# Second step of part two: square-layer work placed around the output projection, and three quarters of GpSimd products placed behind the x3 norm

## The diff under test

TensorE's second step gets a function of its own. All four products of the layer m now come ahead of the output projection (before: two ahead, two behind), then the columns 0 and 1 of the layer n, each as one chain over its four inputs; column 2 stands ahead of `mlp_out` and column 3 behind it. A second ring has the order of the PSUM banks for it. ScalarE's order follows. In the third step (`mlp` = 2) the projection moves behind the second product of m (`o_at` 1) and the transposes of h behind the fourth (`h_at` 3). GpSimd's products of quarters 1 to 3 of group 2 wait for the x3 norm of group 1, where before only quarter 3 did, and VectorE makes that norm ahead of the first half's sums. `AT_X`, the number of scan instructions ahead of the first step's x3 norm, goes from 58 to 54. Left out of the diff are lines that only rename the wait for a free bank.

```diff
@@ -455,7 +455,11 @@
                      for c in range(HC) for j, n in enumerate("gu")]
                   + [(A2, "n0", 4), (A2, "n1", 5), (A2, "n2", 0), (A2, "n3", 1), (A1, "fo", 3),
                      (A2, "y", 5), (A1, "x3T", 4)])
-        ring2 = Ring(None, [(hand, use) for hand, use, _ in turns2], {use: bank for _, use, bank in turns2})
+        place2 = {use: bank for _, use, bank in turns2}
+        ring2 = Ring(None, [(hand, use) for hand, use, _ in turns2], place2)
+        ring2_second = Ring(None, [(A2, f"{n}{c}") for c in range(HC) for n in "ab"] + [(A2, f"m{c}") for c in range(HC)]
+                            + [(A1, "wo"), (A2, "n0"), (A2, "n1"), (A1, "hT")] + [(A1, f"{n}{c}") for c in range(HC) for n in "gu"]
+                            + [(A2, "n2"), (A1, "fo"), (A2, "n3"), (A2, "y"), (A1, "x3T")], place2)
         y_banks = [ring2.bank("y"), ring2.bank("n0")]
@@ -997,7 +1001,7 @@
                 g.tensor_tensor(hn, h1, st_h[:, 3, :].unsqueeze(2).broadcast_to([P, 4, D]), ALU.mult).then_inc(hn_done, 1)
                 g.tensor_tensor(x2t[h], x2t[h], h1, ALU.add).then_inc(x2_added, 1)
-            def step(scan, mlp, last, h, ahead=None, gated=0):
+            def step(scan, mlp, last, h, ahead=None, gated=0, x3_at=3):
                 if last is not None:
                     for c in range(gated, HC):
                         gate_ab(last, c)
@@ -1010,7 +1014,7 @@
                 if scan is not None:
                     if ahead is None:
                         out_products(scan, h, 0, False)
-                    out_products(scan, h, 1, False)
+                    out_products(scan, h, 1, x3_at == 1)
                     out_products(scan, h, 2, ahead is not None)
                     if ahead is not None:
                         gate_ab(ahead, 0)
@@ -1020,7 +1024,7 @@
             g.wait_ge(scores_kept, 32)
             step(0, None, None, 0)
             step(1, 0, None, 1, 0)
-            step(2, 1, 0, 0, None, 2)
+            step(2, 1, 0, 0, None, 2, 1)
             with g.Fori(0, 2) as i:
                 step(2 * i + 3, 2 * i + 2, 2 * i + 1, 1)
                 step(2 * i + 4, 2 * i + 3, 2 * i + 2, 0)
@@ -1541,8 +1545,12 @@
             pe.wait_ge(n_dve, CREDIT + B * N1.total["dve"])
             pe.wait_ge(g_act, CREDIT + B * len(G.order))
+            def wait_free(use, turn):
+                now, before, ring = turn
+                ring.wait_free(pe, use, now, before)
+
             def transposes2(use, turn, srcs):
-                ring2.wait_free(pe, use, *turn)
+                wait_free(use, turn)
                 bank = ps[:, ring2.bank(use), :]
                 for k, src in enumerate(srcs):
                     last = pe.transpose(bank[:, k * P:(k + 1) * P], src, ident[:, :])
...
@@ -1613,12 +1621,21 @@
                 pe.wait_ge(a2_act, CREDIT + A2.emptied(f"m{k}", t))
                 square_layer("n", k, turn, f_h2, hid_b, a2_ready)
+            def column_n(t, turn, c):
+
+                wait_free(f"n{c}", turn)
+                for k in range(HC):
+                    pe.wait_ge(a2_act, CREDIT + A2.emptied(f"m{k}", t))
+                    last = pe.matmul(ps[:, ring2.bank(f"n{c}"), :], f_h2[:, k, c * P:(c + 1) * P], hid_b[:, k, :],
+                                     start=(k == 0), stop=(k == HC - 1))
+                last.then_inc(a2_ready, 1)
+
             def last_out(t, turn, beside):
                 by_token("y", turn, hid_n, f_w3, a2_act, CREDIT + A2.emptied("n0", t) - 1, beside).then_inc(a2_ready, 1)
             def last_out_halves(t, turn):
-                ring2.wait_free(pe, "y", *turn)
+                wait_free("y", turn)
                 for half in range(2):
                     for j in range(2 * half, 2 * half + 2):
                         for c in range(HC):
...
@@ -1664,16 +1681,34 @@
                     turn_x3(mlp, turn, 1 - h)
                 return now
+            def second_step(before):
+
+                now = {A1: 1, A2: 0}
+                turn = (now, before, ring2_second)
+                gates_ab(0, turn)
+                for k in range(HC):
+                    layer_m(0, turn, k)
+                project_o(1, turn)
+                column_n(0, turn, 0)
+                column_n(0, turn, 1)
+                turn_h(1, turn)
+                gates_gu(1, turn)
+                column_n(0, turn, 2)
+                mlp_out(1, turn)
+                column_n(0, turn, 3)
+                last_out(0, turn, lambda: turn_x3(1, turn, 1))
+                return now
+
             turn_mlp_weights()
             pe.wait_ge(w_scaled, 2)
             pe.wait_ge(late_loaded, 3 * 16)
             now = step(0, None, 1, {})
-            now = step(1, 0, 0, now, 1, 3)
+            now = second_step(now)
+            now = step(2, 1, 1, now, 1, 3)
             with pe.Fori(0, 2) as i:
-                step(2 * i + 2, 2 * i + 1, 1, {A1: 2 * i + 1, A2: 2 * i})
                 step(2 * i + 3, 2 * i + 2, 0, {A1: 2 * i + 2, A2: 2 * i + 1})
-            now = step(6, 5, 1, {A1: 5, A2: 4})
-            now = step(7, 6, 0, now)
+                step(2 * i + 4, 2 * i + 3, 1, {A1: 2 * i + 3, A2: 2 * i + 2})
+            now = step(7, 6, 0, {A1: 6, A2: 5})
             step(None, 7, 1, now)
@@ -1980,13 +2015,39 @@
                 elif more:
                     place_wv(t + 1, 1 - h, q - 2)
-            def step(scanned, mlp, last, done, h, more=True, behind=None):
+            def second_step():
+
+                take_ab(0, 0)
+                take_ab(0, 1)
+                keep_history(1, 1, 3)
+                place_behind(1, 1, 3)
+                take_ab(0, 2)
+                take_ab(0, 3)
+                keep_history(2, 0, 0)
+                place_behind(2, 0, 0)
+                for c in range(HC):
+                    take_m(0, c)
+                square_h(1)
+                take_n(0, 0)
+                take2(A1, "hT", 1, hn_T).then_inc(a1_act, 1)
+                keep_history(2, 0, 1)
+                place_behind(2, 0, 1)
+                take_n(0, 1)
+                for c in range(HC):
+                    take_gu(1, 0, c)
+                keep_history(2, 0, 2)
+                place_behind(2, 0, 2)
+                take_n(0, 2)
+                keep_history(2, 0, 3)
+                take_n(0, 3)
+                apply_x3(1, 1)
+                take2(A1, "x3T", 1, x3_T).then_inc(a1_act, 1)
+                place_behind(2, 0, 3)
+
+            def step(scanned, mlp, last, done, h, more=True):
                 if last is not None:
                     for c in range(HC):
                         take_ab(last, c)
-                        if c == 1 and behind is not None:
-                            keep_history(behind, 1 - h, 3)
-                            place_behind(behind, 1 - h, 3)
                 if scanned is not None:
                     keep_history(scanned, h, 0)
                     place_behind(scanned, h, 0)
@@ -2048,7 +2109,7 @@
             keep_history(0, 0, 3)
             place_behind(0, 0, 3)
             step(1, 0, None, None, 1)
-            step(2, 1, 0, None, 0, True, 1)
+            second_step()
             with act.Fori(0, 2) as i:
                 step(2 * i + 3, 2 * i + 2, 2 * i + 1, 2 * i, 1)
                 step(2 * i + 4, 2 * i + 3, 2 * i + 2, 2 * i + 1, 0)
@@ -2695,7 +2756,7 @@
                         .then_inc(half_applied, 1)
                 o.end('DVE_LN4')
-            def step(scanned, mlp, done, h, early_x3=False):
+            def step(scanned, mlp, done, h, early_x3=False, x3_ahead=False):
                 further = upto = lambda n: None
                 if scanned is not None:
                     o_scan = Order(v, scan_done, DVE_SCAN, scanned, CREDIT)
@@ -2707,7 +2768,7 @@
                 if mlp is not None:
                     for r in range(CH):
                         sum_out(mlp, 1, r)
-                        further(1 if early_x3 else 2)
+                        further(1 if early_x3 or mlp == 2 else 2)
                 if done is not None:
                     o_x4 = Order(v, ln4_done, DVE_LN4, done, CREDIT)
                     add_x4(done, 1 - h)
@@ -2727,18 +2788,21 @@
                 if early_x3:
                     upto(AT_X)
                     norm_x3(mlp, 1 - h, Order(v, ln3_done, DVE_LN, mlp, CREDIT))
+                if x3_ahead:
+                    further(DVE_SCAN)
+                    norm_x3(mlp, 1 - h, Order(v, ln3_done, DVE_LN, mlp, CREDIT))
                 if scanned is not None:
                     upto(AT_S if mlp is not None else AT_FIRST)
                     for r in range(CH):
                         sum_out(scanned, 0, r)
                         further(2)
                 further(DVE_SCAN)
-                if mlp is not None and not early_x3:
+                if mlp is not None and not early_x3 and not x3_ahead:
                     norm_x3(mlp, 1 - h, Order(v, ln3_done, DVE_LN, mlp, CREDIT))
             step(0, None, None, 0)
```

(10 more changed lines are left out.)

## What the kernel has to compute

```python
def delta_rule(q, k, v, beta):               # S0 = 0, over the tokens
    Sk  = einsum('bhkv,bhk->bhv', Sm, ki)
    Sm  = Sm + bi * (ki[..., :, None] * (vi - Sk)[..., None, :])
    oi  = einsum('bhkv,bhk->bhv', Sm, qi)

def L1_attn(x):
    o = delta_rule(l2norm(silu(xn @ Wq)), l2norm(silu(xn @ Wk)), silu(xn @ Wv), sigmoid(xn @ Wb))   # xn = rmsnorm(x)
    h = x + o @ Wo
    y = rmsnorm(h)
    return h + silu(y @ Wg) * (y @ Wu) @ Wd

def L1_ffn(x):
    h = silu(x @ w1 * s1) * (x @ w2 * s2)
    h = gelu(h @ h1 * t1)                    # 512 x 512: the layer m
    h = gelu(h @ h2 * t2)                    # 512 x 512: the layer n
    return h @ w3 * s3

x3 = layernorm(x2 + L1_attn(x2))
x4 = layernorm(x3 + L1_ffn(x3))
```

## Baseline

| | |
|---|---|
| median of 3 runs | 1260.49 us (1259.77 to 1260.88) |
| the profiled execution, its own time | 1259.79 us |
| its span in the trace | 1258.0 us |
| TensorE busy | 1123.5 us (89%) |
| VectorE busy | 937.4 us (75%) |
| ScalarE busy | 624.5 us (50%) |
| GpSimd busy | 444.2 us (35%) |

### One profiled run, no edit

One profiled execution on the slowest core, in us unless ns is written; L12 is line 12 of the kernel. 1 busy time (PEld: TensorE's weight loads), 2 busy tenths in 40 slices (PEclk: granted clock), 3 DMA queues, 4 the chain that ended last, 5 costly groups with the idle time before them and its releaser, 6 DMA issues.

```text
span 1258.0 us, 19126 instructions
## 1 busy us (share of the span) xinstructions
PE 1123.5 (89%) x6049; PEld 589.6 (47%) x6049; DVE 937.4 (75%) x2152; ACT 624.5 (50%) x1233; POOL 444.2 (35%) x576
## 2 busy tenths in 40 slices
PE   5989999999999999999999920478999999999997
PEld 3434455554554545545446510243545545555453
DVE  5646737767687887878977999998889898897131
ACT  1161654736637457375474511334555575565542
POOL 3041221312344154361520002453745637546310
PEclk8979999999999999999899975799999999999999
DMA  4221030221322313323112654302022021010000
GB/s 120 77 85 43 7 113 10 85 69 36 118 70 84 104 35 117 79 86 109 46 38 64 168 144 123 85 10 53 18 53 62 18 61 51 19 33 9 17 9 9
DMA packets 85107, 79.83 MB, mean 63 GB/s; under 512 B 42128, under 2 KB 62736, under 8 KB 83024
## 3 DMA queue, kind: packets, MB, share of 16 engines
q1 hardware_dynamic: 84768, 78.88, 22.5%
q10 hardware_dynamic: 272, 0.13, 0.0%
HBM read 43.17 MB, written 35.00 MB: 62 GB/s over the span
## 4 chain that ended last, share of the span: by engine, by line
PE 66%; DVE 20%; ACT 6%; issue 5%; POOL 1%; SPq 1%; DMA 0%; ACTq 0%; DVEq 0%; POOLq 0%
PE ps L1584 15%; PE ps L1565 8%; PE ps L1135 6%; PE ps L1059 5%; PE ps L1094 5%; PE ps L1097 3%; PE ps L1122 3%; PE ps L1104 3%; PE ps L1575 3%; DVE arena L2192 2%; ACT arena L1721 2%; PE ps L1212 2%; PE ps L1202 2%; ACT arena L1694 2%; PE ps L1164 2%
## 5 line engine op out<-in xcount | busy, mean ns | idle before, releaser
L2192 DVE TENSOR_REDUCE arena<-ps 128x4 f32<-128x512 f32 (+2 forms) x192 | 198.1, 1043 | 48.8 <-PE ps L1097 47.2
L1584 PE MATMUL ps<-arena,late 128*128 128x512 f32 x512 | 225.6, 592 | 0.3 <-ACT arena L1915 0.3
L1694 ACT ACTIVATE arena<-ps 128x512 f32<-128x512 f32 (+2 forms) x196 | 106.8, 567 | 220.9 <-PE ps L1059 109.6
L1721 ACT ACTIVATE arena<-ps 128x1024 f32<-128x1024 f32 (+3 forms) x256 | 169.2, 711 | 35.3 <-PE ps L1122 34.0
L869 POOL TENSOR_SCALAR_AFFINE_SELECT arena<-arena 128x512 f32<-128x512 f32 x128 | 90.1, 707 | 234.5 <-ACT arena L1721 234.5
L1584 PEld LDWEIGHTS ps<-arena,late 128*128 128x128 f32 x512 | 95.7, 190 | 113.5 <-issue 111.1
L975 POOL TENSOR_TENSOR arena<-arena 128x256 f32<-128x256 f32 x128 | 93.9, 734 | 132.4 <-issue 89.7
L1915 ACT ACTIVATE arena<-ps,f_s 128x512 f32<-128x512 f32 x128 | 83.3, 688 | 108.8 <-PE ps L1584 98.6
L1565 PE MATMUL ps<-arena,late 128*128 128x512 f32 x256 | 115.0, 601 | 2.1 <-ACT arena L1915 2.1
L1104 PE MATMUL ps<-mask_qk,ident_b 128*128 128x512 bf16 x381 | 101.6, 392 | 15.7 <-DVE arena L2634 15.7
L1135 PE MATMUL ps<-arena 128*32 128x512 f32 (+3 forms) x1024 | 97.5, 459 | 5.3 <-ACT arena L1694 4.2
(11 more groups left out here) (235 smaller groups left out, 1872.6 us busy)
## 6 DMA issues: line engine op xcount, KB each, us to landing
qr<-q_rep SPq DMA_DIRECT2D x16, 512.0 KB, 3.9
kr<-k_rep SPq DMA_DIRECT2D x16, 512.0 KB, 4.9
scan_d<-late SPq DMA_DIRECT2D x6, 1104.0 KB
arena<-scan_d SPq DMA_DIRECT2D x12, 552.0 KB, 7.3
q_rep<-hilo SPq DMA_DIRECT2D x24, 256.0 KB, 3.0
k_rep<-hilo SPq DMA_DIRECT2D x24, 256.0 KB, 3.2
proj_d<-arena SPq DMA_DIRECT2D x8, 768.0 KB, 5.1
late<-proj_d SPq DMA_DIRECT2D x6, 768.0 KB, 4.4
```

The costliest lines, as they stand in the source:

```text
L1584: last = pe.matmul(ps[:, ring2.bank(f"{n}{c}"), :], w[:, k, c * P:(c + 1) * P], src[:, k, :], start=(k == 0), stop=(k == HC - 1))
L1694: return act.activation(dst, src(ps[:, bank, :]), func, **kw)
L1721: act.activation(prob[:, gg % 2, 2 * pr:2 * pr + 2, p_off[jt]:p_off[jt] + w], ps[:, bank:bank + 2, 0:w], ACT.Exp).then_inc(p_taken, 1)
L2192: v.tensor_reduce(heads[:, 2 * pr:2 * pr + 2, gs[0]:gs[-1] + 1], ps[:, at:at + 2, 0:len(gs) * w].rearrange("p q (n w) -> p q n w", w=w), X ...
```

## Measured

The kernel needs nearly the same time, 0.37% less.

The kernel after takes 1254.40 us (median; 1253.48 to 1257.74), the kernel before in the same comparison 1259.98 us (1257.84 to 1260.88). The ratio is 0.9963, with a 95% interval of 0.9952 to 0.9974: 4.7 us faster by the ratio, 5.6 us by the medians. The span of the profiled execution is 1252.6 us.

A forecast was written before the change was run, and what follows sets the result against it. No single engine was taken to bound the second step; a chain through GpSimd's products, four sums and VectorE's x3 norm sets its end. Gains less what is given back leave 2.9 us, with some room -3.5: 1257.0 us, range 1253.0 to 1260.6.

The forecast's parts named there:

- The second term: Second step: all square products of m run while the attention output is on its way, hiding TensorE's 3.9 us wait.
- The third term: Second step: x3 norm no longer waits for sums, 888.6 instead of 896.6, so its transposes come 8 us earlier.
- what is given back: Three quarters of GpSimd's products follow the norm, 12 us ending at 905.2; third step's transposes only 2.9 us earlier.
- the first term: First step: AT_X falls by four scan instructions, about 2.1 us; the x3 norm and TensorE start that much earlier.
- The strongest other way: Third step: four sums moved there make VectorE end its norm 2 us later; kernel takes 1262.5 us; slower given 0.12.

## Looking back

### Why the prediction was right, and which steps of it missed

The time fell by 4.7 us by the ratio of 0.9963; 3.5 us were forecast, faster. The size came near partly by luck: of the three gains that the prediction added up, the two of the new order can't be told from the times, and the granted clock, which is not in its sum, made up for them. Places in the steps below are counted from the first transposes of h, ahead of which no instruction differs, since the two traces already stand 2.3 us apart there.

**The main cause is the smallest part of the diff: four scan instructions moved behind the first step's x3 norm (AT_X 58 to 54).** That line alone, put into the kernel before, gave a ratio of 0.9961 (0.9947 to 0.9974); the whole change with that line taken back took 1259.99 us against 1260.03 us for the kernel before, a ratio of 0.9998 (0.9983 to 1.0012). The prediction had this as the first of three gains and sized it at 2.1 us, the time of the four instructions. The transposes of x3 did come 2.1 us earlier. What was missed is TensorE's clock. Ahead of those transposes TensorE has nothing to do for 3.1 us in the kernel before, and in all three traces with AT_X 58 (two of the kernel before, one of the whole change with that line taken back) the granted clock fell there: means of 0.69 to 0.79 of 2.4 GHz over the eight us of the next gate products, which is a mix of its two levels, 1.2 and 2.4 GHz. With AT_X 54 TensorE is idle for 1.0 us, and the clock stayed at 1.00 in all five traces. The gate products took 7.1 us instead of 8.8 to 9.1. Together the first product of the square layer m starts 4.55 us earlier in the kernel after than in the same kernel with AT_X 58: 2.14 from the scan instructions, 0.45 from the transposes, 1.95 from the gates. So 2.4 us are the clock's; that split is read from the traces, as no run holds the clock alone. The first two of these gates also stand ahead of GpSimd's last quarter of products, which starts 4.55 us earlier too, and behind it come the sums, the attention output and the output projection. The Trainium skill, "TensorE: Matmul & The Clock Gate", section "Why this matters for your kernels", asks for no long idle gaps of TensorE between bursts of matmuls, as it goes back to the lower clock behind one; the traces agree at this place, with 3.1 us of idle time against 1.0. At other places gaps of 2.5 to 4.9 us had either outcome: behind 3.9 us ahead of the output projection the clock stayed at 1.00 in the first trace of the kernel before, behind 4.3 to 4.9 us there it fell in three others, and behind 2.5 us in the third step it fell with AT_X 58 (0.82) and not in the kernel after (1.00).

**The second term, the hidden wait of 3.9 us ahead of the output projection, was read rightly and is not a gain by itself.** With four products of m ahead of it TensorE doesn't wait there. In the kernel with AT_X 54 alone the wait stays, at 4.3 us, the clock falls behind it as well (the two products of m that follow take 8.76 us instead of 7.03), and the time is still the same within the intervals (0.9961 against 0.9963).

**The third term, the x3 norm and transposes of the second step 8 us earlier, was nearly right in size, and so was what is given back:** the transposes came 9.8 us earlier. But GpSimd's twelve us of products behind the norm hold the third step's gates, TensorE waits 2.5 us for the first of them, and the third step's transposes come only 3.4 us earlier, 2.9 forecast. Of that 2.1 us are the first term, and what the clock gave is in it too. Against the kernel with AT_X 54 alone the transposes of the second step come 8.2 us earlier and those of the third 1.8 us. (The prediction put the third step's first product of m in the kernel before at 912.4 us of its trace; it starts at 912.23, which changes nothing.) With AT_X 58 the new order came out even with the kernel before; what it adds beside AT_X 54 is 1.5 us in single traces (433.6 against 435.2 us behind the first transposes of h) and nothing that the times can tell. The kernel before alone differed by 2.6 us between two traces. So whether the new order brings anything of its own stays open. In the third step the output projection and the transposes of h also moved back, and VectorE's scan is spread differently between its sums; no run takes these back alone, so their share is open too.

**GpSimd's wait was taken for a cost alone, and that step was wrong.** The prediction put the wait's twelve us only on the side of what is given back. With GpSimd's second and third quarter of products not waiting for the norm, and all else as in the kernel after, the kernel took 1257.35 us, a ratio of 0.9980, and the time from the first transposes of h to the end was 3.5 us longer than there. The norm took 9.3 us instead of 4.4. Two small instructions of the norm, each with two operands in SBUF, were held up by the products for 1.91 and 3.31 us instead of 0.17 and 0.16. The Trainium skill, "SBUF — State Buffer", sections "Who interferes with whom" and "Summary: rules for kernel authors", says that a VectorE instruction with two inputs in SBUF contends with a GpSimd instruction that reads SBUF, and that the second to issue waits for the first; the trace agrees that the products hold such an instruction up, but 3.31 us is longer than any single product (0.74 us), so here the wait went on over several of them. In the kernel before the norm stood behind sums that themselves waited for products, so that most of the products were over when it began, and this cost did not show: its first small instruction took 0.49 us and ended with the last product.

**The parts of the new order need one another.** With the norm put back behind the sums, and GpSimd's wait taken back with it, the kernel took 1257.39 us; with TensorE's and ScalarE's second step in the old order 1258.32 us: both medians are above that of AT_X 54 alone (1255.42 us). With the old norm order TensorE, which has done its square products early, stands idle for 5.1 us and runs on at a lower clock (a mean of 0.62 from 897 to 905 us). With the old TensorE order the norm waits 2.8 us for TensorE, the three quarters of products behind it come late for VectorE's sums, and the third step's residual and transposes of h come 3.4 and 3.3 us later than with AT_X 54 alone. It was expected that taking back the norm's place or the wait would bring 1.5 and 3.5 us more; both lost time.

**The strongest other way** that the prediction named, VectorE ending the third step's norm later because four sums move into that step, did not come about: its addition of the residual came 2.5 us and its norm 2.6 us earlier.

The spans of the two profiled executions differ by 5.4 us: 3.1 us behind the first transposes of h and 2.3 us ahead of them. The latter lies where no instruction differs; near 630 us the granted clock was 0.80 in one trace and 1.00 in the other. A second trace of the kernel before was 2.6 us longer behind these transposes and 2.4 us shorter ahead of them, at the same total, so one trace of each is too few to say how much of the timed gain lies where.

### What to carry to other kernels

Idle time of TensorE can have a second price: look at the granted clock of the stretch behind a gap, and at whether the same matmuls take longer there, before a wait is priced at its own length. The price differs between executions (7.33 and 9.02 us for the same products behind the same 2.5 us gap), so look in more than one trace. Here an early norm was worth nothing while GpSimd's products held up its small instructions, so move the products with it, and look for two-operand instructions whose time is many times that of their like. When a change has several parts, take each back alone: here the one-line part gave as much as the whole.

### What was not expected of the hardware

- A VectorE instruction on 128x4 elements with both inputs in SBUF took 3.31 us beside GpSimd products of 0.28 to 0.73 us each, and 0.16 us without them. VectorE's scan instructions on 128x256 elements with one operand in SBUF and one in PSUM took 0.60 to 0.64 us beside products and without them.
- The same kernel had its stretches at the lower clock at different places in two executions: behind the wait ahead of the output projection the granted clock was 1.00 in one and 0.79 in the other, and from the first transposes of h to the end the same instructions took 436.7 and 439.3 us.
